# A decoder layer: reciprocal standard deviations on ScalarE and VectorE, a plain fp32 gate, and another order of work in the convolution's steps

## The diff under test

ScalarE computes ln of the variance and exp of -0.5 times that, and VectorE brings this rough value through one Newton step in three small instructions; GpSimd keeps only the last tile's power. Queries are normed two tiles ahead (`nn`), with a fourth x2 buffer. The normed x3 is turned a step later. The gate is one fp32 product, with neither operand split. VectorE adds four of the first chunk's slots onto four others, so that TensorE sums five there. GpSimd scatters a tile's six copies in one go. The orders within `step` change on four engines.

```diff
-                step(tile(s), tile(s - 1), tile(s - 2), tile(s + 1))
+                step(tile(s), tile(s - 1), tile(s - 2), tile(s + 1), tile(s + 2))
...
-            def rows_rstds(k, q, x):
-
-                first, last = 0 if q else 1, 2 if x else 1
-                if q:
-                    pool.wait_ge(q_stats, q.n + 1)
-                if x:
-                    pool.wait_ge(x3_stats, x.n + 1)
-                g.tensor_tensor(ve[:, first:last], rows_mv[:, first:last, 1], eps[:, first:last], ALU.add).then_inc(rows_eps, 1)
-                pool.wait_ge(rows_eps, k + 1)
-
-                wait(pool, q_normed, min(k, HS))
-                wait(pool, x3_normed, k - 2)
-                g.tensor_tensor(rstd[:, first:last], ve[:, first:last], half_neg[:, first:last],
-                                ALU.pow).then_inc(rows_rstd, 1)
+            def finish_rstd():
+                pool.wait_ge(x3_stats, HS)
+                g.tensor_tensor(ve[:, 1:2], rows_mv[:, 1:2, 1], eps[:, 1:2], ALU.add).then_inc(rows_eps, 1)
+                pool.wait_ge(rows_eps, 1)
+                pool.wait_ge(x3_normed, HS - 1)
+                g.tensor_tensor(rstd[:, 1:2], ve[:, 1:2], half_neg[:, 1:2], ALU.pow).then_inc(last_rstd, 1)
...
-            def step(cur, x, sh, nx):
-                begun = tile(cur.n - 3)
-                if begun:
-                    scatter(begun, 1, 5)
-                if nx or x:
-                    rows_rstds(cur.n + 1, nx, x)
-                if begun:
-                    scatter(begun, 5, TOP)
-                if sh:
-                    scatter(sh, 0, 1)
+            def step(cur, x, sh, nx, nn):
+                if sh and cur.n < HS - 1:
+                    scatter(sh, 0, TOP)
...
+            def x3_mean(t):
                 act.wait_ge(x3_made, t.n + 1)
-
+                mean_of(x3[t.p], unread_x3 if t.n < HS - 2 else unread_q, 1, x3_means)
+
+            def x3_variance(t):
+                var_of(x3[t.p], unread_x3 if t.n < HS - 2 else unread_q, 1, t, x3_means, x3_stats)
...
+            def rough_rstd(k, q, x):
+
+                first, last = 0 if q else 1, 2 if x else 1
+                if q:
+                    act.wait_ge(q_stats, q.n + 1)
+                if x:
+                    act.wait_ge(x3_stats, x.n + 1)
+                a.activation(var_ln[:, first:last], rows_mv[:, first:last, 1], ACT.Ln, bias=eps[:, 0:1]).then_inc(rows_ln, 1)
+                act.wait_ge(rows_ln, k + 1)
+                a.activation(rough[:, first:last], var_ln[:, first:last], ACT.Exp, scale=-0.5).then_inc(rows_rough, 1)
+
+            def norm_q(t):
+                act.wait_ge(rows_shifted, t.n + 1)
+                wait(act, q_turned, t.n)
+                a.activation(xq, x2_in[t.f], ACT.Identity, bias=shift[:, 0:1], scale=rstd[:, 0:1]).then_inc(q_normed, 1)
+
+            def norm_x3(t):
+                act.wait_ge(rows_shifted, t.n + 4)
...
-            def round_x3(t):
+            def take_x3T(t):
                 act.wait_ge(x3_turned, t.n + 1)
-                a.copy(x3T_hi[:, :, :], misc_b[:, 0:D].rearrange("p (c n) -> p c n", c=DC)).then_inc(x3T_hi_ready, 1)
+                a.copy(x3T[:, :, :], misc_b[:, 0:D].rearrange("p (c n) -> p c n", c=DC)).then_inc(x3T_ready, 1)
...
-            def step(cur, x, sh, nx):
+            def step(cur, x, sh, nx, nn):
                 if sh:
-                    gate_exponent(sh)
+                    take_x3T(sh)
                 if cur.n == HS - 1:
 
                     act.wait_ge(conv_taken, 4 * (HS - 1))
                     act.wait_ge(q_turned, HS)
                     round_x(units[0])
+                if nn:
+                    q_statistics(nn)
+                if x:
+                    x3_mean(x)
+                if sh:
+                    gate_exponent(sh)
+                if x:
+                    x3_variance(x)
                 if nx:
-                    q_statistics(nx)
-                if x:
-                    x3_statistics(x)
-                if nx:
-                    norm_q(nx)
+                    take_qT(nx)
+                if nn or x:
+                    rough_rstd(cur.n + 2, nn, x)
                 if x:
                     norm_x3(x)
-                if nx:
-                    take_qT(nx)
-                if x:
-                    round_x3(x)
+                if nn:
+                    norm_q(nn)
 
             take_attT(B - 1)
             q_statistics(tile(0))
+            rough_rstd(0, tile(0), None)
             norm_q(tile(0))
             take_qT(tile(0))
+            q_statistics(tile(1))
+            rough_rstd(1, tile(1), None)
+            norm_q(tile(1))
             all_steps(step)
...
+            def newton_scaled(k, q, x):
+
+                c = columns(q, x)
+                dve.wait_ge(rows_rough, k + 1)
+                v.scalar_tensor_tensor(out=newton[:, 0, c], in0=rows_mv[:, c, 1], scalar=EPS, in1=rough[:, c],
+                                       op0=ALU.add, op1=ALU.mult).then_inc(rows_newton, 1)
+
+            def newton_squared(k, q, x):
+                c = columns(q, x)
+                dve.wait_ge(rows_newton, k * 2 + 1)
+                v.scalar_tensor_tensor(out=newton[:, 1, c], in0=newton[:, 0, c], scalar=-0.5, in1=rough[:, c],
+                                       op0=ALU.mult, op1=ALU.mult).then_inc(rows_newton, 1)
+
+            def newton_rstd(k, q, x):
+                c = columns(q, x)
+                dve.wait_ge(rows_newton, k * 2 + 2)
+
+                wait(dve, q_normed, min(k, HS))
+                wait(dve, x3_normed, k - 3)
+                v.scalar_tensor_tensor(out=rstd[:, c], in0=newton[:, 1, c], scalar=1.5, in1=rough[:, c],
+                                       op0=ALU.add, op1=ALU.mult).then_inc(rows_rstd, 1)
+
             def shift_rows(k, q, x):
-
-                first, last = 0 if q else 1, 2 if x else 1
+                c = columns(q, x)
                 dve.wait_ge(rows_rstd, k + 1)
-                v.scalar_tensor_tensor(out=shift[:, first:last], in0=rows_mv[:, first:last, 0], scalar=16.0,
-                                       in1=rstd[:, first:last], op0=ALU.mult, op1=ALU.mult).then_inc(rows_shifted, 1)
+                v.scalar_tensor_tensor(out=shift[:, c], in0=rows_mv[:, c, 0], scalar=16.0, in1=rstd[:, c],
+                                       op0=ALU.mult, op1=ALU.mult).then_inc(rows_shifted, 1)
+
+            def newton_all(k, q, x):
+                newton_scaled(k, q, x)
+                newton_squared(k, q, x)
+                newton_rstd(k, q, x)
+                shift_rows(k, q, x)
...
+            def add_half(t):
+
+                dve.wait_ge(conv_taken, t.n * 4 + 2)
+                v.tensor_tensor(z[0][:, 0:4 * GP], z[0][:, 0:4 * GP], z[0][:, 4 * GP:8 * GP], ALU.add).then_inc(half_added, 1)
...
-            def rest_x3(t):
-                dve.wait_ge(x3T_hi_ready, t.n + 1)
-                v.tensor_tensor(x3T_lo[:, :, :], misc_b[:, 0:D].rearrange("p (c n) -> p c n", c=DC),
-                                x3T_hi[:, :, :].bitcast(F32), ALU.subtract).then_inc(x3T_lo_ready, 1)
...
-            def step(cur, x, sh, nx):
-                if sh:
-                    rest_x3(sh)
+            def step(cur, x, sh, nx, nn):
                 mix(cur, 0)
                 mix(cur, 1)
-                if sh:
-                    gate_maximum(sh)
-                if cur.n == HS - 1:
-                    rest_x(units[0])
+                add_half(cur)
                 if nx and nx.n > 1:
                     toep_diag(nx)
                     make_kv(nx, 0)
                 if x:
                     make_x3(x)
                 if sh:
-                    gate_weights(sh)
-                mix(cur, 2)
-                if nx or x:
-                    shift_rows(cur.n + 1, nx, x)
-                if sh:
-                    place_rows(sh)
+                    gate_maximum(sh)
                 if nx and nx.n > 1:
                     make_kv(nx, 1)
                 if x:
                     name_rows(x)
+                if sh:
+                    gate_weights(sh)
+                if nn or x:
+                    newton_scaled(cur.n + 2, nn, x)
+                    newton_squared(cur.n + 2, nn, x)
+                    newton_rstd(cur.n + 2, nn, x)
+                    shift_rows(cur.n + 2, nn, x)
+                mix(cur, 2)
+                if sh:
+                    place_rows(sh)
+                if cur.n == HS - 1:
+                    rest_x(units[0])
                 mix(cur, 3)
...
-            shift_rows(0, t0, None)
+            newton_all(0, t0, None)
+            newton_all(1, tile(1), None)
...
-                pe.wait_ge(conv_taken, t.n * 4 + 2 * lc + 2)
+                if lc == 0:
+                    pe.wait_ge(half_added, t.n + 1)
+                else:
+                    pe.wait_ge(conv_taken, t.n * 4 + 4)
 
                 wait(pe, x3_made, t.n)
-                for s in range(SLOTS):
```

(148 more changed lines are left out.)

## What the kernel has to compute

```python
x = x + attention(layernorm(x))
# xattn: v = k = ctx, q = layernorm(x); H = 16 heads of 8 rows, L = D = 256
kv = einsum('bhil,bhjl->bijhl', k_, v_)
y = irfft(rfft(kv, n=512) * rfft(ssm_kernel, n=512), n=512)[..., :L]
out = y + kv * D[None, None, None, :, None]
x = x + einsum('bijhl,bhil->bjhl', out, q_)
# ffn on layernorm(x)
scores = softmax(xn @ gate_w.T)
topk_w, topk_ids = top_k(scores, 6)
topk_w = topk_w / (topk_w.sum(-1, keepdims=True) + 1e-20)
x = x + sum_e combine[:, e] * swiglu(xn, w13[e], w2[e]) + swiglu(xn, sw13, sw2)

def layernorm(x):
    return (x - mean(x)) / sqrt(var(x) + 1e-5)
```

## The kernel as it stood

| | before |
|---|---|
| time, median of 3 runs | 685.33 us |
| the profiled execution | 686.62 us, span 684.9 us |
| mean granted clock of TensorE | 0.98 |
| busy over the span: PE, DVE, ACT, POOL | 642.9, 476.9, 397.7, 422.7 us |
| busy in the 10 us from 340 to 350 us: PE, DVE, ACT, POOL | 9.93, 7.98, 5.05, 7.30 us |
| the nine slots' sum on PE (L1587), whole run | 576 passes, 73.4 us |

### One profiled run, no edit

One profiled execution on the slowest core, in us unless ns is written; L12 is line 12 of the kernel. 1 busy time (PEld: TensorE's weight loads), 2 busy tenths in 40 slices (PEclk: granted clock), 3 DMA queues, 4 the chain that ended last, 5 costly groups with the idle time before them and its releaser, 6 DMA issues.

```text
span 684.9 us, 16371 instructions
## 1 busy us (share of the span) xinstructions
PE 642.9 (94%) x4646; PEld 594.5 (87%) x4646; DVE 476.9 (70%) x1489; ACT 397.7 (58%) x1231; POOL 422.7 (62%) x463
## 2 busy tenths in 40 slices
PE   3799999999999799999999999999999999999994
PEld 2788888888888688888888899999999999999993
DVE  3689889889988467778777675566666666566551
ACT  1667777777777344454444555666566666666551
POOL 6634553563563106777777674788777777777724
PEclk9799999999999899999999999999999999999998
DMA  3194223223222214555556449988888888888697
GB/s 119 57 319 120 72 79 105 72 79 105 71 72 84 71 58 150 170 170 166 169 171 184 141 106 209 190 145 146 138 135 139 135 136 137 137 138 137 109 205 103
DMA packets 76867, 89.88 MB, mean 131 GB/s; under 512 B 10888, under 2 KB 70920, under 8 KB 76296
## 3 DMA queue, kind: packets, MB, share of 16 engines
q0 software_dynamic: 25728, 34.42, 29.4%
q1 hardware_dynamic: 51080, 54.71, 28.1%
HBM read 45.62 MB, written 47.65 MB: 136 GB/s over the span
## 4 chain that ended last, share of the span: by engine, by line
PE 71%; DMA 10%; ACT 6%; DVE 5%; issue 4%; POOL 3%; SPq 0%; POOLq 0%; DVEq 0%; ACTq 0%
PE bank L1587 10%; PE bank L1487 6%; PE bank L1406 5%; PE bank L1407 5%; PE bank L1408 5%; PE bank L1578 5%; PE bank L1463 4%; DMA routed_sum<-scratch 4%; PE bank L1653 3%; PE bank L1623 3%; DMA out_x<-routed_sum 3%; PE bank L1501 3%; PE bank L1433 2%; PE bank L1470 2%; PE bank L1458 2%
## 5 line engine op out<-in xcount | busy, mean ns | idle before, releaser
L770 POOL DMA_INDIRECT routed_sum<-scratch x75 | 116.7, 1555 | 35.7 <-ACT scratch L959 14.0
L722 POOL DMA_INDIRECT routed_rows<-scratch,slots x96 | 95.5, 995 | 28.8 <-issue 28.8
L1240 DVE SCALAR_TENSOR_TENSOR scratch<-scratch,bank 128x176 f32<-128x176 f32 x112 | 44.6, 398 | 85.5 <-ACT scratch L935 85.5
L935 ACT ACTIVATE scratch<-bank 128x176 f32<-128x176 f32 x144 | 45.9, 319 | 91.6 <-PE bank L1408 90.4
L1406 PE MATMUL bank<-wu_hi,xT_hi 128*128 (+1 forms) x288 | 93.8, 326 | 0.0
L1407 PE MATMUL bank<-wu_lo,xT_hi 128*128 (+1 forms) x288 | 93.1, 323 | 0.0
L1408 PE MATMUL bank<-wu_hi,xT_lo 128*128 (+1 forms) x288 | 92.8, 322 | 0.0
L844 ACT ACTIVATE scratch<-bank,nmax 128x128 f32<-128x128 f32 x256 | 72.0, 390 | 18.1 <-DVE nmax L1085 17.8
L1587 PE MATMUL bank<-ident,scratch 128*128 128x128 f32 x576 | 73.4, 283 | 2.3 <-DVE scratch L1177 2.3
L1587 PEld LDWEIGHTS bank<-ident,scratch 128*128 128x128 f32 x576 | 68.4, 195 | 3.1 <-issue 2.5
L1487 PEld LDWEIGHTS bank<-scratch 128*128 128x128 f32 x512 | 65.1, 196 | 2.0 <-issue 1.2
(11 more groups left out here) (197 smaller groups left out, 1751.6 us busy)
## 6 DMA issues: line engine op xcount, KB each, us to landing
scratch<-routed_rows SPq DMA_DIRECT2D x112, 136.5 KB, 2.6
scratch<-in_w_up SPq DMA_DIRECT2D x16, 396.0 KB, 3.3
scratch<-in_w_dn SPq DMA_DIRECT2D x16, 288.0 KB, 3.8
routed_sum<-pad_row SPq DMA_DIRECT2D x2, 2176.0 KB, 12.4
scratch<-in_x SPq DMA_DIRECT2D x32, 128.0 KB, 2.1
out_x<-routed_sum POOLq DMA_DIRECT2D x8, 512.0 KB, 9.6
scratch<-in_ctx_t SPq DMA_DIRECT2D x16, 192.0 KB
routed_rows<-pad_row SPq DMA_DIRECT2D x17, 136.5 KB, 3.0
```

The costliest lines, as they stand in the source:

```text
L722: g.indirect_dma_start(xs, bass.IndirectOffsetOnAxis(ap=slots[:, t.r * 8 + k:t.r * 8 + k + 1], axis=0), rows[t.r], None).then_inc(x_scatte ...
L770: g.indirect_dma_start(targets[b % ARRAYS], bass.IndirectOffsetOnAxis(ap=ids, axis=0), y_out[u.x % Y_BUFS], None, compute_op=ALU.add).then ...
```

## A guess before measuring

TensorE was taken to bound the 9.13 us step, then VectorE at about 8.75 us. From 685.3 us, 5.5 saved over 14 steps and 2 lost at the first mix gave 682, rounded to 681.5 for a shorter last gate; range 672 to 689.

## Timing with the edit

Change in run time: +5.9%.

The changed kernel takes 726.89 us (median of 4 runs, 724.36 to 727.64) against 686.02 us for the kernel before (median of 4 as well): a ratio of 1.0586, 95% interval 1.0543 to 1.0628. It is slower by about 41 us. The profiled execution spans 725.9 us against 684.9.

The account below looks back on a forecast made before the run.

Parts of the forecast that it names:

- the bound moves from TensorE to VectorE: In each tile step: TensorE's work falls from 9.93 us in 10 to 7.8 us, VectorE sets about 8.75 us.
- TensorE's shorter sum: In each step on TensorE: one of two slot sums falls from 18 passes to 10, about 0.95 us less.
- VectorE's new work: In each step on VectorE: half-slot add and three Newton links come, rest of x3 (0.42 us) goes, making 8.45 us.
- the half-slot add: In each step on VectorE: an add of 512 columns, about 0.65 us, scaled from 640 columns in 0.82 us.
- a Newton link: In each step on VectorE: one of three small instructions, about 0.2 us each with their waits.
- The 0.3 us of waits: In each step: VectorE waits for the exponent and for ScalarE's rough rstd, some 0.3 us on top of 8.45.
- The failed step: In each step: VectorE's wait for ScalarE's rough rstd, put with the exponent's wait at some 0.3 us.
- the strongest rival: Ln and exp share no table: two 1.28 us loads per step, 714 us; slower by over 1% had chance 0.16.
- the first multiplication: Ahead of the steps: the first mix, at 239.37 us, also waits for tile 1's rstd, about 2 us later.
- GpSimd's pow is not on the path: In each step on GpSimd: the pow does not set the path, and the scatters still fit into the step.
- The gain from the shorter step: Over 14 steps: 0.38 us less a step, about 5.5 us off the kernel's time.

## Afterwards

### Why the prediction was wrong

The cause of the loss is the table loads. The changed kernel took 726.89 us against 686.02. Ln and exp, one after the other on ScalarE, each loaded a table of its own, 36 loads of 1.28 us in 18 pairs, and VectorE stood idle for their result. With a table set that holds both loaded ahead by hand, and nothing else changed, the same kernel took 684.19 us, a ratio of 0.9997 to the kernel before (0.9975 to 1.0018). The other way round, with the same ln and exp added to the kernel before, that kernel took 705.12 us in one run instead of 685.56.

The prediction was 681.5 us, between 672 and 689. Point by point:

- That the bound moves from TensorE to VectorE held once the loads were gone, but only just: in that kernel VectorE is busy 9.51 of 10 us with no wait in the step, and TensorE, busy 9.84, waits 0.15 us in it for VectorE. TensorE's shorter sum was sized well (0.95 us less said): ten passes take 1.36 us, where eighteen take 2.27.
- VectorE's new work: the half-slot add measured 0.69 us (0.65 said), a Newton link 0.2 us (0.2 said). The 0.3 us of waits that were added on top did not come. That leaves 8.45 us of the 8.75 that were said; the step without loads was 8.2 us, and the last 0.25 us was not traced.
- The failed step is the wait for the rough rstd, which ScalarE makes by ln and exp in its order: together with the wait for the exponent it was put at 0.3 us a step, with no table load in it and no reason given why none would come. The changed kernel's trace has a load of 1.28 us ahead of each of the two; VectorE waited 33.6 us in 14 steps for their result, 2.31 us in a common one, and the common step became 10.62 us. The prediction named this as the strongest rival, with a step of about 11 us and 714 us, but kept it outside its range and gave a slower kernel a chance of 0.16.
- The rival's price was too low as well, and its step too long: the common one was 10.62 us. Left out were the six loads ahead of the first x3 (the sum over a tile's slots plus x2), 7.7 us: the first multiplication came 5.4 us late, where 2 were said, and the first x3 6.8 us; with the set loaded ahead they came 0.3 and 0.9 us late. And the steps' mean was 11.20 us. From 255 to 410 us VectorE also waited for the context tile (2.5 us) and for a slower sum on TensorE (2.1 us), and the last two steps were 8.3 us longer than in the kernel before.
- That GpSimd's pow is not on the path held for the old order. In the new one, with the pow put back alone and ln, exp and Newton gone, VectorE idled 15.4 us for it in 13 steps, as GpSimd was inside its row of scatters of 0.96 us each, and the kernel took 690.06 us.
- The gain from the shorter step was to show in the time. Without the table loads the last x3 came 4.4 us earlier and the span was 3.4 us shorter in the traces, but over ten runs the time did not move beyond its interval. That its 684.19 us lies near the predicted 681.5 is in part luck: the step was shorter than said, and waits that the sum did not have took the rest. With the next context tile's load issued ahead of the store of the normed x3 as well, the steps kept to 8.2 us and the kernel took 679.64 us, a ratio of 0.9917 (0.9888 to 0.9946). The granted clock from 255 to 355 us was 1.00 in it, and 0.98 without the earlier load; what each of the two brought was not separated.

The Trainium skill, page "ScalarE: Activation LUTs", section "Table sets: the hidden batching unit", has ln then exp as one load, since the set natural_log_exp_and_others holds both. By that rule the change would have come out near 684 us. The trace of the kernel with the set loaded by hand agrees, with 684.19 us and no load in a step; the trace of the changed kernel, whose loads were placed automatically, does not, with two loads in each of 18 pairs. There the measurement decides: that such a set exists did not make it the one that was loaded.

The Trainium skill, in the section "What ACT_TABLE_LOAD costs" of the same page, gives 1283 ns for the load and with a drain about 2.66 us for each switch. The trace agrees with the 1283 ns, and shows no drain behind it: the ln starts at 346.76 us, where its load, from 345.47 us and 1.28 us long, ends. Nor does one stand ahead of it: ScalarE's idle time ahead of 18 loads is 0.3 us in all. By the page's full figure a step would have grown by about 5.3 us over the one without loads, an estimate; it grew by 2.4 us.

### What to carry to other kernels

Before ScalarE gets a second kind of function inside a loop, look at which table is loaded for each, not only at whether one table could serve both; count the table loads in the built kernel, two per step against a handful. An operation that is cheap by its size is dear where a chain of small dependent steps hangs on it: 2.57 us of loads made the step 2.4 us longer, as VectorE, in order, had no other work in front. When another engine becomes the one that sets the step, look again at waits that cost nothing before: in the kernel before, a wait of 0.67 us for the context tile left the steps at their length, and with the set loaded ahead one of 1.53 us came with a step of 9.83 us instead of 8.2. More lead for that load, 4.9 us instead of 2.8, took these waits away.

### What the runs showed of the hardware

A load of a table took 1283 ns on the mean in every kernel, and the next ScalarE instruction started within 0.02 us of its end. The same eighteen passes of a sum took 2.27 us in most steps, but 3.9 us in others of the changed kernel (at 274.06 and 383.17 us); the granted clock is 0.83 in the rows from 270 to 280 and from 380 to 390 us, where part of the time is at the lower of TensorE's two levels (1.2 GHz), and 1.00, all at 2.4 GHz, in the one from 340 to 350. What set those steps apart stays open: TensorE had been idle 0.50 us ahead of the slow sums, and as long ahead of sums that took 2.27 us. In the kernel with the set loaded ahead and the context load earlier, where TensorE is busy 97.9 of the 100 us from 255 to 355 us, the clock is 1.00 there and the same sum took 2.27 us in each step. What the slower sums cost in all was not separated; up to 410 us VectorE waited 2.1 us for them.
